# A sort's payload words packed from two fp16 halves, with payloads and lane numbers read from PSUM

### Which function is being tuned?

```python
h = relu(layernorm(x))
row, col = concat(src, self), concat(dst, self)
ew = concat(ones(200000), full(6250, 2.0))
sums = segment_sum(h[col] * ew[:, None], row)        # layer 0
cnt = segment_sum(ew_ones, row)
x = x + relu(concat(sums / max(cnt, 1), h) @ kernel + bias)
h = relu(layernorm(x))
q, k, v = h[src] @ Wq.T + bq, h[dst] @ Wk.T + bk, h[dst] @ Wv.T + bv   # layer 1
e = exp(clip(per_head_dot(q, k) / 4, -10, 10))
out = segment_sum(e / (segment_sum(e, src)[src] + 1e-8) * v, src) + h
x = x + layernorm(out) * gamma + beta
```

### What was edited?

The two fp16 halves of a payload, in two rows (`pcs`) before, lie side by side in one 32-bit word (`payload`). In place of `pw`, one product of 2 x 8 x 122 fp16 elements in SBUF for each chunk, `payloads_by_block` makes products of 8 x 42 fp32 words for each 42 columns and puts them in PSUM bank 1. `val` is then a product of 8 x 16 x 6 fp32 words, with one operand in PSUM, instead of 16 x 16 x 6 fp16 elements with both in SBUF; it takes the same bytes, and `place` reads its halves with a step of 12 fp16 elements instead of 6. `oh_t` compares with a copy of the lane numbers in bank 1, as fp32, instead of the fp16 ones in SBUF. Bank 1 is so taken from the ranks: from chunk 2 on they use bank 0 alone, and each rank product waits for the reduction of the one before it; chunks 0 and 1 alternate between banks 0 and 3, and the fourth group of sums waits until bank 3 is free of ranks. The rows `slot_row`, `bin0_row` and `run_row`, from which registers are loaded, are padded to a multiple of 16 int32 words.

```diff
--- before.py
+++ after.py
@@ -144,7 +144,8 @@
     sorting = ExitStack()
     b0_b = sbp(sorting, "b0_b", [P, D], FP32)
     bin_b = sbp(sorting, "bin_b", [P, COLS], FP16)
-    pcs = sbp(sorting, "pcs", [P, 2, COLS], FP16)
+    payload = sbp(sorting, "payload", [P, COLS], FP32)
+    halves = payload[:, :].bitcast(FP16).rearrange("p (c l) -> p c l", l=2)
     lb = sbp(sorting, "lb", [P, CHUNKS, BINS + 1], FP32)
     ones_b = sbp(sorting, "ones_b", [P, P], FP16)
     earlier = sbp(sorting, "earlier", [P, P], FP16)
@@ -214,9 +215,9 @@
         dig = table("dig", [3, T], FP16)
         oh_j = table("oh_j", [JS, T], FP16)
         oh_w = table("oh_w", [BLK, T], FP16)
-        pw = table("pw", [2, BLK, T], FP16)
         oh_t = table("oh_t", [2, PB, P], FP16)
-        val = table("val", [2, 2 * BLK, JS, PB], FP16)
+        val = table("val", [2, BLK, JS, PB], FP32)
+        val_half = val[:, :, :, :, :].bitcast(FP16)
         low = table("low", [P], FP32)
         vv = table("vv", [P], FP32)
         v_i = table("v_i", [P], I32)
@@ -233,8 +234,9 @@
         binT = table("binT", [BLK, JS], BF16)
         negx = table("negx", [2, INC], FP32)
         slot_f = sbp(phase, "slot_f", [1, INC], I32)
-        slot_row = sbp(phase, "slot_row", [1, 2, INC], I32)
-        bin0_row = sbp(phase, "bin0_row", [1, 2, INC], I32)
+        slot_rows = sbp(phase, "slot_row", [1, 2, -(-INC // 16) * 16], I32)
+        bin0_rows = sbp(phase, "bin0_row", [1, 2, -(-INC // 16) * 16], I32)
+        slot_row, bin0_row = slot_rows[:, :, 0:INC], bin0_rows[:, :, 0:INC]
         away = table("away", [2, G, P], BF16)
         oh0 = table("oh0", [OHR, G, P], BF16)
         own_s = oh0[:, :, :, :].rearrange("p a b c -> p (a b c)").bitcast(FP32)[:, 0:OWN * 2 * D]\
@@ -251,7 +253,8 @@
 
         cum = table("cum", [BINS], FP32)
         nb = table("nb", [BINS], FP32)
-        run_row = sbp(phase, "run_row", [1, 2, 2, BINS], I32)
+        run_rows = sbp(phase, "run_row", [1, 2, 2, -(-BINS // 16) * 16], I32)
+        run_row = run_rows[:, :, :, 0:BINS]
         end_row = sbp(phase, "end_row", [1, BINS], I32)
         tl_i = table("tl_i", [BINS], I32)
         tl = table("tl", [BINS], FP32)
@@ -292,10 +295,10 @@
         s_rankr = sem("s_rankr")
         s_val = sem("s_val")
         s_plc = sem("s_plc")
-        s_low = sem("s_low")
         s_v = sem("s_v")
         s_dst = sem("s_dst")
         s_vt = sem("s_vt")
+        s_low = sem("s_low")
         s_vTs = sem("s_vTs")
         s_inc = sem("s_inc")
         s_x0 = sem("s_x0")
@@ -350,6 +353,11 @@
 
 
         total0 = lambda u: bank[(5, 6, 7, 3)[u % 4]]
+
+
+        rank_bank = lambda k, r: bank[(0, 3)[r % 2] if k < 2 else 0]
+        lanes_at = bank[1][:, 384:384 + P]
+        by_block = bank[1][:, 0:BLK * OB].rearrange("p (w t) -> p w t", t=OB)
 
         with nc.Block() as block:
             @block.sync
@@ -574,8 +582,8 @@
                     c.inc(v.tensor_scalar(out=dst_e[:, a:b], in0=dst_e[:, a:b], scalar1=1023, scalar2=None,
                                           op0=ALU.bitwise_and))
                     after(v, c)
-                    c.inc(v.tensor_tensor(out=pcs[:, 1, a:b], in0=src_i[:, a:b], in1=tmp_i[:, a:b], op=ALU.add))
-                    c.inc(v.tensor_copy(pcs[:, 0, a:b], dst_e[:, a:b]))
+                    c.inc(v.tensor_tensor(out=halves[:, a:b, 1], in0=src_i[:, a:b], in1=tmp_i[:, a:b], op=ALU.add))
+                    c.inc(v.tensor_copy(halves[:, a:b, 0], dst_e[:, a:b]))
                     after(v, c)
 
                 def one_hot(o, io, numbers):
@@ -633,7 +641,7 @@
                         if b0 == 0:
                             after(v, c)
                         v.tensor_reduce(out=posg[:, b0 // RB, 0:m],
-                                        in_=bank[r % 2][:, 0:(b1 - b0) * m].rearrange("p (b t) -> p t b", t=m),
+                                        in_=rank_bank(k, r)[:, 0:(b1 - b0) * m].rearrange("p (b t) -> p t b", t=m),
                                         axis=AX.X, op=ALU.max).then_inc(s_rankr, 1)
 
                 def digits(k, beside=()):
@@ -666,23 +674,30 @@
                     for u in beside[3:4]:
                         pair(u)
                     after(v, c)
+
+                def payloads_by_block(q):
+                    k, a, _ = steps[q]
+                    n = min(OB, tiles_of(k) - a)
+                    v.wait_ge(s_val, 2 * q)
                     c.inc(v.tensor_tensor(
-                        out=pw[:, :, :, 0:m], in0=oh_w[:, :, 0:m].unsqueeze(1).to_broadcast([P, 2, BLK, m]),
-                        in1=pcs[:, :, k * T:k * T + m].unsqueeze(2).to_broadcast([P, 2, BLK, m]), op=ALU.mult))
+                        out=by_block[:, :, 0:n], in0=oh_w[:, :, a:a + n],
+                        in1=payload[:, k * T + a:k * T + a + n].unsqueeze(1).to_broadcast([P, BLK, n]), op=ALU.mult))
                     after(v, c)
 
                 def values(q):
                     k, a, b = steps[q]
+                    if a % OB == 0:
+                        payloads_by_block(q)
                     if q >= 2:
                         v.wait_ge(s_plc, q - 1)
                     v.tensor_tensor(out=oh_t[:, q % 2, 0:b - a, :],
-                                    in0=iota_l[:, :].unsqueeze(1).to_broadcast([P, b - a, P]),
+                                    in0=lanes_at.unsqueeze(1).to_broadcast([P, b - a, P]),
                                     in1=dig[:, 0, a:b].unsqueeze(2).to_broadcast([P, b - a, P]),
                                     op=ALU.is_equal).then_inc(s_val, 1)
-                    shape = [P, 2 * BLK, JS, b - a]
+                    shape = [P, BLK, JS, b - a]
                     v.tensor_tensor(
                         out=val[:, q % 2, :, :, 0:b - a],
-                        in0=pw[:, :, :, a:b].rearrange("p l w t -> p (l w) t").unsqueeze(2).to_broadcast(shape),
+                        in0=by_block[:, :, a % OB:a % OB + b - a].unsqueeze(2).to_broadcast(shape),
                         in1=oh_j[:, :, a:b].unsqueeze(1).to_broadcast(shape), op=ALU.mult).then_inc(s_val, 1)
 
                 def slots(k):
@@ -876,6 +891,7 @@
                 v.wait_ge(s_const, 1)
                 bins_one_hot(0)
                 v.wait_ge(s_const, CONSTS)
+                c.inc(v.tensor_copy(lanes_at, iota_l[:, :]))
                 normalise(0)
                 scale(0)
                 block_counts(0)
@@ -996,8 +1012,8 @@
                         if b0 == 0:
                             t.wait_ge(s_row[k % 2], 16 * (k // 2 + 1))
                         if r >= 2:
-                            t.wait_ge(s_rankr, r - 1)
-                        o = bank[r % 2][:, 0:(b1 - b0) * m]
+                            t.wait_ge(s_rankr, r - 1 if k < 2 else r)
+                        o = rank_bank(k, r)[:, 0:(b1 - b0) * m]
                         t.matmul(o, rank_w[:, :], oh[:, k % 2, b0:b1, 0:m], start=True, stop=False)
                         t.matmul(o, sel[:, b0 // RB, :], rows[:, k % 2, 0:b1 - b0, 0:m],
                                  start=False, stop=True).then_inc(s_rank, 1)
@@ -1010,7 +1026,7 @@
                     for j in range(b - a):
                         for l in range(2):
                             ins = t.matmul(bank[4][:, l * P:(l + 1) * P],
-                                           val[:, q % 2, l * BLK:(l + 1) * BLK, :, j].rearrange("p w j -> p (w j)"),
+                                           val_half[:, q % 2, :, :, 2 * j + l].rearrange("p w j -> p (w j)"),
                                            oh_t[:, q % 2, j, :], start=(a == j == l == 0),
                                            stop=(b == tiles_of(k) and j == b - a - 1 and l == 1))
                     ins.then_inc(s_plc, 1)
@@ -1045,6 +1061,8 @@
                         for part in of_cut:
                             t.lower_ap(part)
                     t.wait_ge(s_oh0, u + 1)
+                    if u == 3:
+                        t.wait_ge(s_rankr, 2 * RANK_GROUPS)
 
                     m = (g * G + G - 1) // GLOT
                     if m < len(lots_of(k)):
```

### What did one profiled run look like?

The page is one execution under the profiler, slowest core; times in us unless marked ns, Lnnn a source line. Parts: engine busy times, 40 slices in busy tenths (PEclk is TensorE's granted clock), DMA queues, the critical chain, the costliest instruction groups (busy, mean ns, idle before and its releaser), DMA issues. The chain is left out here.

```text
span 4425.2 us, 71751 instructions
## 1 busy us (share of the span) xinstructions
PE 2423.8 (55%) x17659; PEld 2066.2 (47%) x17659; DVE 3022.5 (68%) x8484; ACT 1907.9 (43%) x5540; POOL 3277.5 (74%) x3337
## 2 busy tenths in 40 slices
PE   6655555555555555444456655555555655555553
PEld 4444444444444444433335554555455554555552
DVE  8767667667667667655365777777777777777777
ACT  5343643643653553644554333333333333333334
POOL 4777777777777777777756777777777777777776
PEclk9656666666666666756567778777878778788776
DMA  4332332332332332333444444444444444444443
GB/s 123 92 99 76 103 99 76 104 99 76 104 96 76 105 97 76 104 97 93 98 122 137 133 132 130 132 133 130 132 132 132 131 132 132 132 130 132 133 130 89
DMA packets 258615, 495.79 MB, mean 112 GB/s; under 512 B 73683, under 2 KB 168395, under 8 KB 258220
## 3 DMA queue, kind: packets, MB, share of 16 engines
q0 software_dynamic: 153968, 371.50, 30.5%
q1 hardware_dynamic: 102544, 117.41, 9.4%
q10 hardware_dynamic: 1708, 2.30, 0.2%
HBM read 471.43 MB, written 59.32 MB: 120 GB/s over the span
## 5 line engine op out<-in xcount | busy, mean ns | idle before, releaser
L541 POOL DMA_INDIRECT got<-hk_table,dst x1563 | 1629.0, 1042 | 510.6 <-issue 464.3
L1577 POOL DMA_INDIRECT kv<-kv_table,dst_i x1611 | 1527.8, 948 | 500.5 <-issue 490.9
L1059 PE MATMUL bank<-got,oh 128*128 x2187 | 592.5, 281 | 956.7 <-issue 381.9
L1715 PE MATMUL bank<-qs,ohT 128*128 x3222 | 643.8, 351 | 861.6 <-DVE prod L1597 826.2
L800 DVE TENSOR_TENSOR acc<-acc,bank 128x129 f32 x2187 | 634.9, 290 | 660.0 <-PE bank L1061 221.4
L1715 PEld LDWEIGHTS bank<-qs,ohT 128*128 128x128 f32 x3222 | 537.7, 248 | 969.9 <-issue 701.4
L1059 PEld LDWEIGHTS bank<-got,oh 128*128 128x128 bf16 x2187 | 279.5, 128 | 1074.8 <-issue 873.1
L1163 ACT ACTIVATE away<-iota,negx 128x128 bf16<-128x128 f32 x2187 | 707.3, 386 | 0.0
L1683 ACT ACTIVATE wv_s<-att 128x24 f32<-128x24 f32 x537 | 119.6, 223 | 1267.7 <-DVE wv_s L1618 1209.2
L1169 ACT ACTIVATE oh<-away 128x384 bf16<-128x384 bf16 x733 | 383.2, 523 | 588.4 <-PE bank L1061 547.2
L1725 PE MATMUL bank<-wv_s,oh_f 128*128 128x136 f32 x3222 | 624.6, 345 | 7.2 <-DVE wv_s L1618 7.1
(11 more groups left out here) (240 smaller groups left out, 2954.7 us busy)
## 6 DMA issues: line engine op xcount, KB each, us to landing
lane_r<-lane_of_slot SPq DMA_DIRECT2D x269, 192.0 KB, 3.3
slots_by_bin<-sorted_chunk SPq DMA_DIRECT2D x637, 61.0 KB
kv<-kv_table,dst_i POOLq DMA_INDIRECT x1611, 2.8
got<-hk_table,dst POOLq DMA_INDIRECT x1563
kv_table<-new_kv SPq DMA_DIRECT2D x12, 512.0 KB, 2.9
hk_table<-hk POOLq DMA_DIRECT2D x6, 772.0 KB, 5.3
own_part<-oh SPq DMA_DIRECT2D x24, 128.0 KB, 1.8
out<-o SPq DMA_DIRECT2D x12, 256.0 KB
```

What stands on the lines that cost most here:

```text
L541: g.indirect_dma_start(out=got[:, (tile0[k] + t) % RING0, :], out_offset=None, in_=hk_d, in_offset=bass.IndirectOffsetOnAxis(dst0[:, k % 2 ...
L1059: t.matmul(o, w, low, start=True, stop=False)
L1577: g.indirect_dma_start(out=kv[:, r, i, :], out_offset=None, in_=kv_d, in_offset=bass.IndirectOffsetOnAxis(dst_i[:, t:t + 1], 0))\
L1715: ins = t.matmul(bank[1 + u % 3][:, i * D:(i + 1) * D], ohT[:, u % 4, i * P:(i + 1) * P], rows[i], start=True, stop=True)
```

### How fast was the old version?

| what | value |
|---|---|
| time, median of 3 runs | 4431.17 us (4420.56 to 4431.25) |
| profiled execution: its own time / its span | 4426.95 us / 4425.2 us |
| VectorE (DVE) busy | 3022.5 us, 68% |
| GpSimd (POOL) busy | 3277.5 us, 74% |
| TensorE (PE) busy / its granted clock, mean | 2423.8 us, 55% / 0.711 |
| ScalarE (ACT) busy | 1907.9 us, 43% |
| gathers of layer 0, POOL, line 541 | 1563, 1629.0 us busy, mean 1042 ns, idle before them 510.6 us |
| gathers of layer 1, POOL, line 1577 | 1611, 1527.8 us busy, mean 948 ns, idle before them 500.5 us |

### What was predicted before the run?

The prediction took GpSimd's row gathers to bound the kernel between 111 and 2240 us: 110 us won, less 35 lost at the consumers, plus 5 on later steps, so 4431 - 80 = 4351 us, between 4300 and 4412 us.

### Did it help?

The edit saved 3.0% of the run time.

The kernel with the change takes 4293.82 us (median of 4 runs, 4283.85 to 4296.26), the one before 4428.23 us in the same sitting: ratio 0.9699, 95% interval 0.9678 to 0.9719, so 3.0% or some 134 us faster. The forecast was 4351 us, with 4300 as the lower bound.

The account below looks back on a forecast made before the run.

Parts of the forecast that it names:

- The bound: Layer 0, 111 to 2240 us: GpSimd's 1563 row gathers, one after another, hold the kernel.
- the size of the stretch: GpSimd's gathers: mean 1042 ns against 949 ns undisturbed, 93 ns x 1563 = 145 us lost.
- some 110 of them: GpSimd's gathers: some 110 us of the 145 should go once val has one operand in PSUM.
- a third lost at the consumers: TensorE and VectorE behind the gathers: little slack per chunk, so 35 of the 110 us don't reach the end.
- padding counted as nothing: The padded rows that registers are loaded from: priced at nothing.
- the forecast had 5: Later steps, after the gathers: some 5 us saved by less waiting of PE (TensorE).
- val's faster mode: VectorE's val, 1536 elements in 973 ns from two SBUF operands: this mode keeps GpSimd out, oh_t does not.
- four fifths of the stretch: val and pw: about four fifths of VectorE's faster-mode time beside the gathers, hence some 110 of 145 us.
- The feared side: 143 one-bank rank groups each wait about 1 us, eating 110 us and 30 more: 4460 us; slower by over 0.3%: 0.08.

### Why the change made the kernel faster by 134 us, and why the forecast of 80 was too small

**The cause.** Layer 0 lasts as long as GpSimd's 1563 row gathers, one after another. VectorE's oh_t and val both had two operands in SBUF, and a gather that started while one of them ran waited for its end. With one operand of each in PSUM the mean gather fell from 1042 to 966 ns, 120 us of busy time. The gathers' idle time fell by 16 us more, because padded rows shortened the register loads of TensorE and VectorE (longest 5.7 and 5.5 us before, 1.8 and 1.9 us after), and the consumers kept up with the faster gathers. The last gather starts 139 us earlier; what follows is 4 us shorter.

**The bound and the size of the stretch: right.** The forecast held that the gathers set the time, that 145 us were lost in stretched ones, and that some 110 of them would go. 120 went. That layer 0 ends with its gathers held in both kernels.

**The step that failed: a third lost at the consumers, and padding counted as nothing.** The forecast took 35 us back because gathers and the sums of their rows had little slack for each other, and gave the padded rows no price and no reason. For the unpadded kernel the give-back is about right: with the change but without the padding the time was 4353 us against 4421 before; the gathers' busy time was 125 us shorter, but their idle time 52 us longer, with 99 us of waits for TensorE. But the padding was part of the change, and with it the idle time fell by 16 us in place of rising by 35. The padding was worth 59 us with fast gathers by the medians, 66 by the ratios, and 22 us beside the held gathers of the kernel before (4399 against 4421 us, padding alone). The profile before had shown what was missed: register loads of slot_row from 0.5 to 5.7 us, and TensorE's waits with no releaser of up to 6.0 us. Padding the run rows alone, which SyncE reads, left 4355 us, so it was TensorE's and VectorE's rows that counted. Between the forecast of 80 us and the 143 us between the profiled executions lie 63 us: 35 that were not given back, 16 of less idle time, 10 of busy time beyond the 110, and 2 elsewhere (7 where the forecast had 5).

**The mechanism was misread, and the 110 us came out by luck.** The forecast said that only val's faster mode held GpSimd, and that oh_t did no harm, since a gather that oh_t overlapped took 0.95 us. That gather had started 0.17 us before oh_t. Overlap is not what counts, the start is: of 112 gathers that started under oh_t in most of the layer (330 to 1900 us) the excess over 949 ns was 42 us, and of 86 under val 52 us. With the lane numbers back in SBUF, oh_t held gathers and the kernel took 4337 us; with the payload products back in SBUF, val as fp32 words without a faster mode held them, and it took 4335 us. The forecast credited val and the product `pw` with four fifths of the stretch. They had about half (56 of 115 us), so val freed alone would have given some 70 us of the 145 (an estimate from these shares). The change happened to free oh_t as well.

**The feared side did not come.** The lost second bank for the ranks was to cost up to 143 us. In the kernel before, made to share one bank, it cost nothing (ratio 1.0002, interval 0.9993 to 1.0011), and in the kernel after TensorE waited for the reductions 13 us in most of the layer.

**What the packing is for.** Without it, with the same operands in PSUM, val took 1.75 us in place of 0.95, and the kernel 4378 us, though the mean gather was as short (963 ns). The fp32 word carries both halves through one element, so that the PSUM operand costs VectorE nothing.

### What carries over to other kernels?

Where GpSimd issues gathers back to back, look for VectorE instructions with two SBUF operands, and count which one runs when a gather starts, not which overlap it. Put one operand in PSUM if that does not slow the instruction, else cut it in shorter ones: with the bins one-hots made by four instructions of at most 0.44 us in place of one of 1.2 us the kernel took 4272 us, 0.9674 of the kernel before where the change alone has 0.9699, while the same one-hots from PSUM gave nothing (4286 us, 0.9702). And when a change makes the bounding engine faster, ask what the others' longest waits are; here some 60 us hung on the byte at which a row of register values begins.

### What did the runs show of the hardware that I had not expected?

- A VectorE product of 768 elements in 0.95 us, half the rate of the fastest ones here, held a gather that started under it if it had two SBUF operands: 1.56 and 1.63 us in place of 0.95. In the median the gather lost what was left of the instruction less 0.13 us. The reverse does not hold: a product that starts while a gather runs took its usual 0.95 us, and the gather was not held either. The Trainium skill (SBUF — State Buffer, "SBUF: two separate sides") has GpSimd's instruction hold the pair for its whole length as well; for gathers the timelines show otherwise.
- A register load of 24 words takes 1.62 us, or 67 ns a word, from the first row of its tile, and 5.68 us on TensorE, 237 ns a word, from a second row that begins 692 or 696 bytes later (173 and 174 words). From one that begins 704 bytes later (176 words) it takes 1.62 us too. For SyncE's loads of 12 words rows of 49 words were slow (2.47 us in the median), rows of 52 and 64 words fast (0.75 us). The distances of 208, 256 and 704 bytes are multiples of 16; those of 196, 692 and 696 are not. Loads of two words took 0.52 to 0.55 us from either row.
- A product with its wide operand in PSUM cost the same as from SBUF where the latter had no faster mode: 947 against 957 ns for 768 fp32 elements. Where the latter had one, it cost more: a bins one-hot of 2058 elements 2.29 us in place of 1.23.
